# The experts' weights fetched by ScalarE's queue in sixteen pieces during the first batch, in an attention and mixture-of-experts kernel

## The chip, the core and the metric

The kernel runs on one core of a Trainium2 chip. The metric is device time in microseconds: the median of several executions of the same program with the same inputs. Engines are called TensorE (PE in the rows, its weight loads PEld), VectorE (DVE), ScalarE (ACT), GpSimd (POOL) and SyncE (SP). A name with a q (SPq, ACTq) is an engine's own sequencer, which starts DMAs.

## What is computed

One transformer layer with layer norms behind its two halves, on eight batches of 512 tokens of 128 channels, all in float32. The attention has 16 heads of 8 channels; the second half sends each token to one of eight experts with a hidden layer of 512.

```python
zn = (z - mean(z)) / sqrt(var(z) + 1e-5) * ln_w + ln_b
q, k, v = split(zn @ W_qkv + b_qkv)              # 16 heads of 8
attn = softmax(q @ k.T / sqrt(8))                # per head, 512 x 512
x = layernorm(z + z + (attn @ v) @ W_proj + b_proj)
pb = softmax(x @ gate_w + gate_b)                # 8 experts
e = argmax(pb)
y = gelu(x @ w1[e] + b1[e]) @ w2[e] + b2[e]      # w1: 8 x 128 x 512, w2: 8 x 512 x 128
out = layernorm(x + pb[e] * y)                   # per token, its one expert
```

## The kernel before

**Batches, units, quarters.** The attention of one batch is cut into four units of four heads each. A unit is again cut into four quarters (`kc`, blocks of 128 keys). For each quarter TensorE makes the scores of the four heads (L1212), ScalarE their exponentials (`exps`, L1026), and TensorE the product with the values one quarter later (`pv`, L1224). The softmax needs the maximum of each row of scores. It is found two units ahead: TensorE makes the scores once more in the other orientation (`maximum_scores`, L1205), VectorE reduces them (`maximum`, L709), GpSimd splits the maxima into three bfloat16 parts (`split_maxima`, L507), TensorE turns them into rows (`maxima_to_rows`, L1231, once per unit), ScalarE copies them out of PSUM (`copy_mrow`, L1037), and SyncE moves them by DMA into the operand of the scores (`mrow_out`, L307 to 311). The scores of a unit then come out with the maximum already subtracted, so TensorE waits at the start of each unit for these DMAs: `pe.wait_ge(mrow_in[g], MROWS * (b + 1))` (L1378).

**The order of the work** is written out by hand, one program per engine, in functions `slots` that go through the four units of a batch. Batch 0 is written out, batches 1 to 5 are a loop, batches 6 and 7 are written out again. In SyncE's `slots` (L333) each unit waits until the scores of the units before it are all there (`pair_ok`), writes zero rows (L291), loads q and k of a unit three ahead from DRAM (L300, three DMAs of 96 KB, and L303, one of 288 KB, all with repeated rows), and then waits for the copied maxima and sends them off (L308 to 310). In the first unit of a batch from batch 1 on, eight stores of a later batch's q and k parts follow (L287).

**The weights of the experts** lie in two SBUF tensors: `w1_sb` holds for each expert 512 columns of w1, 4 of b1 and 128 of b2 (`WCOLS` = 644), `w2_sb` 512 columns. SyncE starts four DMAs for them (L354 to 360) behind its `slots(0, ...)`, that is behind batch 0 and ahead of the loop over batches 1 to 5. VectorE and TensorE wait for them only ahead of the experts' stage (L893, L1443).

```python
            slots(0, True, False, True, False)
            w1e = w1_sb[:, :].rearrange("p (e c) -> p e c", e=E)
            sp.dma_start(w1e[:, :, 0:FF], w1.rearrange("e d f -> d e f"))\
              .then_inc(sm["moe_weights"], 16)
```

**ScalarE's `slots`** (L1080) goes through the quarters of each unit: in the second quarter it copies the maxima row, in each it makes two exponentials of 1024 columns, and in the third and fourth unit of a batch it also copies the projections of a later batch out of PSUM (L1054 to L1077). It starts no DMA before the padding rows of the experts' stage (`store_pads`, L238).

**The experts' stage** runs behind the attention, in tiles of 128 sorted tokens, with the weights chosen by a table. The change leaves it as it is.

Of the kernel before, what the change touches and what calls it, by code (L numbers as in the profile page):

```python
# [29 lines left out]
P = 128  # L30
B, S, D = 8, 512, 128
H, DH = 16, 8
E, FF = 8, 512
QB = S // P
# [19 lines left out]
FC = FF // P  # L54
B1 = FF
B2 = B1 + FC
WCOLS = B2 + D
# [12 lines left out]
ROUND = 1.5 * 2.0 ** 23  # L70


def build(nc, z, ln_w, ln_b, w_qk, w_v, b_qk, b_v, w_proj, b_proj, gate_w, gate_b, w1, b1t, w2, b2, out):
    ctx = ExitStack()
    with ctx:
        def sb(name, shape, dt=F32):
            return ctx.enter_context(nc.sbuf_tensor(name, shape, dt))

        def sem(name):
            return ctx.enter_context(nc.semaphore(name))  # L80
# [24 lines left out]
        w1_sb = sb("w1_sb", [P, E * WCOLS])  # L105
        w2_sb = sb("w2_sb", [P, E * FC * D])
# [94 lines left out]
        sm = {n: sem(n) for n in names}  # L201
# [10 lines left out]
        FIRST = 16 * 2  # L212
        STORE = FIRST * NG
        MROWS = 16 * PARTS
        QK_WEIGHTS, WEIGHTS, MOE_WEIGHTS = 16 * 4, 16 * 6, 16 * 4

        block = ctx.enter_context(nc.Block())

# [45 lines left out]
        def _(sp):  # L264
# [68 lines left out]
            def slots(b, first, last, later, stored):  # L333
                for g in range(NG):
                    s = NG * b + g
                    if not (last and g > 0):
                        if not (first and g == 0):
                            sp.wait_ge(sm["pair_ok"], 2 * QB * s)
                        zeros((g + 3) % NG)
                        if g == 1:  # L340
                            if first:
                                sp.wait_ge(parts_out[1], STORE)
                            else:
                                sp.wait_ge(parts_out[0], STORE * (b + 1) - FIRST)
                        load(b + (g + 3) // NG, (g + 3) % NG)
                    if not (last and g == NG - 1):
                        mrow_out(s + 1, (g + 1) % NG)
                    if g == 0 and stored:
                        sp.wait_ge(sm["later_lo"], 2 * b)
                        store_parts(b + 1, 0, range(NG), parts_out[0])  # L350

            slots(0, True, False, True, False)
            w1e = w1_sb[:, :].rearrange("p (e c) -> p e c", e=E)
            sp.dma_start(w1e[:, :, 0:FF], w1.rearrange("e d f -> d e f"))\  # L354
              .then_inc(sm["moe_weights"], 16)
            sp.dma_start(w2_sb[:, :].rearrange("p (e c d) -> p (e c) d", e=E, d=D),
                         w2.rearrange("e (c f) d -> f (e c) d", f=P)).then_inc(sm["moe_weights"], 16)
            sp.dma_start(w1e[:, :, B1:B2], b1t).then_inc(sm["moe_weights"], 16)
            sp.dma_start(w1e[:, :, B2:WCOLS], b2.rearrange("(o e) d -> o e d", o=1).to_broadcast([P, E, D]))\
              .then_inc(sm["moe_weights"], 16)  # L360
            with sp.Fori(1, B - 2) as b:
                slots(b, False, False, True, True)
            slots(B - 2, False, False, False, True)
# [618 lines left out]
        def _(act):  # L982
# [37 lines left out]
            def exps(s, kc, jp):  # L1020
                n = 2 * QB * s + 2 * kc + jp
                act.wait_ge(sm["pair_ok"], n + 1)
                if not (isinstance(s, int) and s == 0 and kc < 2):
                    act.wait_ge(sm["pv_ok"], QB * s + kc - 1)
                k = GRP * (kc % 2) + 2 * jp
                A.activation(probs[:, k:k + 2, :], ps[:, 2 * jp:2 * jp + 2, :], ACT.Exp, scale=SCALE)\  # L1026
                 .then_inc(sm["exp_ok"], 1)

            def copy_pv(s, g, b=None):
                act.wait_ge(sm["pv_ok"], QB * (s + 1))  # L1030
                if g == 0 and b is not None:
                    act.wait_ge(sm["tr_ok"], QB * b)
                A.activation(oT[:, g, :], ps[:, 6, :], ACT.Copy).then_inc(sm["pv_copied"], 1)  # L1033

            def copy_mrow(v):
                act.wait_ge(sm["mT_ok"], v + 1)
                A.activation(mrow[:, :], ps[0:PARTS * GRP, MISC, :], ACT.Copy).then_inc(sm["mrow_ok"], 1)  # L1037

            def copy_oT(ob, qb):
                act.wait_ge(sm["oT_ok"], QB * ob + qb + 1)  # L1040
                bank, oT_ = (4 + qb, x1T[:, P * qb:P * (qb + 1)]) if is_last(ob) else (MISC, oT_sb[:, :])
                A.activation(oT_, ps[:, bank, 0:P], ACT.Copy).then_inc(sm["oT_copied"], 1)

            def copy_x1T(ob):
                act.wait_ge(sm["x1T_ok"], ob + 1)
                A.activation(x1T[:, :], ps[:, MISC, :], ACT.Copy).then_inc(sm["x1T_copied"], 1)
# [5 lines left out]
            def later_znT(a):  # L1052
                act.wait_ge(sm["later_zT"], a + 1)
                A.activation(znT[:, 0, :], ps[:, MISC, :], ACT.Identity, bias=ln_bc[:, 0:1],  # L1054
                             scale=ln_wc[:, 0:1]).then_inc(sm["later_znT"], 1)

            def later_copy(a, side, first):
                act.wait_ge(sm[("later_q", "later_k")[side]], a + 1)
                if side == 0 and not first:
                    act.wait_ge(sm["later_rest"], 2 * a)  # L1060
                A.activation(rest[:, 0, side], ps[:, MISC, :], ACT.Identity, bias=b_qkc[:, side:side + 1])\
                 .then_inc(sm["later_qk_copied"], 1)

            def later_his(a):
                act.wait_ge(parts_out[0], STORE * (a + 1) - FIRST)
                for side in range(2):
                    act.wait_ge(sm["later_qk_copied"], 2 * a + side + 1)
                    A.activation(parts[:, 0, side, 0], rest[:, 0, side], ACT.Copy).then_inc(sm["later_hi"], 1)

            def later_mids(a):  # L1070
                for side in range(2):
                    act.wait_ge(sm["later_rest"], 2 * a + side + 1)
                    A.activation(parts[:, 0, side, 1], rest[:, 1, side], ACT.Copy).then_inc(sm["later_mid"], 1)

            def later_values(a):
                act.wait_ge(sm["later_v"], a + 1)
                A.activation(v_all[:, bass.ds(QB * (a + 2), QB), :].rearrange("p c d -> p (c d)"),  # L1077
                             ps[:, MISC, :], ACT.Copy).then_inc(pr["v_all_ok"][0], 1)

            def slots(b, first, last, later):  # L1080
                for g in range(NG):
                    s = NG * b + g
                    for kc in range(QB):
                        if kc == 1 and not (last and g == NG - 1):
                            act.wait_ge(mrow_in[g], MROWS * (b + 1))
                            copy_mrow(s + 1)
                        exps(s, kc, 0)
                        if not first:
                            if (g, kc) in PROJECT_AT:
                                copy_oT(b - 1, PROJECT_AT[g, kc])  # L1090
                            if (g, kc) == (3, 1):
                                copy_x1T(b - 1)
                        exps(s, kc, 1)
                        if later:
                            if (g, kc) == (2, 2):
                                later_znT(b)
                            if (g, kc) == (2, 3):
                                later_copy(b, 0, first)
                            if (g, kc) == (3, 0):
                                later_copy(b, 1, first)  # L1100
                            if (g, kc) == (3, 1):
                                later_his(b)
                            if (g, kc) == (3, 2):
                                later_values(b)
                            if (g, kc) == (3, 3):
                                later_mids(b)
                        if kc == 0 and not (first and g == 0):
                            copy_pv(s - 1, (g - 1) % NG, None if first else b)
                        if not first and (g, kc) == (3, 2):
                            gate_exp(b - 1)  # L1110

            copy_mrow(0)
            slots(0, True, False, True)
            with act.Fori(1, B - 2) as b:
                slots(b, False, False, True)
            slots(B - 2, False, False, False)
# [376 lines left out]


_INS = ["z", "ln_w", "ln_b", "w_qk", "w_v", "b_qk", "b_v", "w_proj", "b_proj", "gate_w", "gate_b",
        "w1", "b1t", "w2", "b2"]


# [29 lines left out]
```

## Time and profile before

| | us |
|---|---|
| median of 3 timed runs | 625.6 (625.16 to 626.72) |
| span of the profiled execution, first to last instruction | 623.9 |
| TensorE busy in it | 544.2 (87%) |
| VectorE busy | 455.1 (73%) |
| ScalarE busy | 398.0 (64%) |
| GpSimd busy | 262.7 (42%) |

The profile is of one execution, which is not one of the timed ones; nothing but its span is known of its time. Busy times count compute instructions; a sequencer that starts a DMA or waits does not count as busy. Matmuls are pipelined and their ends are modelled. The granted clock is TensorE's, as a share of 2.4 GHz (0.50 is 1.2 GHz). The DMA share is the mean busy share of the core's 16 DMA engines, and can read slightly over 1.

### The profile page before, as it was taken

What the parts mean: (1) busy time and instruction counts of PE and PEld (TensorE: products, weight loads), DVE (VectorE), ACT (ScalarE), POOL (GpSimd) and SP (SyncE); (2) the same over time, 40 slices, a digit from 0 to 9 for tenths busy, and PEclk for the clock granted to TensorE, in tenths of its full rate; (3) what the DMA queues carried; (4) which work ended last, traced back from release to release, by engine and by line L of the source; (5) the groups of instructions that cost most, each with busy time, mean ns of one, the idle gap of its engine ahead of it and who ended that gap; (6) DMA issues with size and microseconds to landing.
All of it is one profiled execution on the core that took longest, in us unless ns stands there. A gap on an engine that the chain in (4) does not pass through costs nothing.

```text
span 623.9 us, 12254 instructions
## 1 busy us (share of the span) xinstructions
PE 544.2 (87%) x3353; PEld 255.5 (41%) x3354; DVE 455.1 (73%) x1069; ACT 398.0 (64%) x662; POOL 262.7 (42%) x534
## 2 busy tenths in 40 slices
PE   3458999959999999999999999999999943999960
PEld 1212223323434344343434334433333233999950
DVE  8568887938788878878887887888786143777750
ACT  2302677737877786777678677767667812788850
POOL 6300322223555436455633644522240433277774
PEclk9855999979999999999999999999999965999995
DMA  6313113831131113112211411131110003121200
GB/s 158 81 57 106 45 52 104 252 105 50 46 90 58 46 41 115 53 49 67 80 42 39 116 54 52 53 98 41 43 55 2 0 18 86 37 70 56 63 35 15
DMA packets 32495, 40.96 MB, mean 66 GB/s; under 512 B 6158, under 2 KB 24769, under 8 KB 32460
## 3 DMA queue, kind: packets, MB, share of 16 engines
q1 hardware_dynamic: 29612, 36.05, 19.1%
q0 software_dynamic: 2272, 4.24, 2.0%
q8 instruction: 15, 0.25, 0.2%
q10 hardware_dynamic: 576, 0.27, 0.1%
q14 instruction: 20, 0.16, 0.1%
HBM read 28.64 MB, written 11.51 MB: 64 GB/s over the span
## 4 chain that ended last, share of the span: by engine, by line
PE 69%; DMA 7%; DVE 7%; issue 6%; POOL 5%; SPq 3%; ACT 2%; POOLq 0%; DVEq 0%; ACTq 0%
PE ps L1224 19%; PE ps L1205 19%; PE ps L1212 16%; DVE negm L709 3%; DMA out<-oT,out_number 2%; PE ps L1242 2%; PE ps L1462 2%; PE ps L1301 2%; PE ps L1231 1%; PE ps L1471 1%; POOL out L613 1%; PE ps L1272 1%; DMA ks<-k_parts 1%; DMA k_parts<-parts 1%; POOL frstd L601 1%
## 5 line engine op out<-in xcount | busy, mean ns | idle before, releaser
L709 DVE TENSOR_REDUCE negm<-ps 128x1 f32<-128x512 f32 x480 | 315.0, 688 | 75.8 <-PE ps L1205 74.1
L1026 ACT ACTIVATE probs<-ps 128x1024 f32<-128x1024 f32 x256 | 252.2, 1021 | 116.5 <-PE ps L1212 115.6
L1205 PE MATMUL ps<-ks,qs 96*128 96x512 bf16 x480 | 184.5, 389 | 12.7 <-DMA qs<-mrow 7.1
L1212 PE MATMUL ps<-qs,ks 96*128 96x512 bf16 x512 | 154.3, 385 | 0.2
L1224 PE MATMUL ps<-probs,vs 128*32 128x512 f32 x1024 | 137.3, 608 | 0.2 <-ACT probs L1026 0.2
L1205 PEld LDWEIGHTS ps<-ks,qs 96*128 96x128 bf16 x480 | 46.2, 98 | 169.7 <-DVE negm L709 141.4
L507 POOL CAST negm_p<-negm 128x16 bf16<-128x16 f32 x32 | 6.2, 195 | 148.1 <-DVE negm L709 121.8
L1212 PEld LDWEIGHTS ps<-qs,ks 96*128 96x128 bf16 x512 | 49.7, 99 | 44.9 <-ACT probs L1026 5.0
L1136 ACT ACTIVATE rest<-ps,probs 128x128 f32<-128x128 f32 x156 | 44.9, 381 | 12.5 <-PE ps L1462 12.3
L613 POOL DMA_INDIRECT out<-oT,out_number x36 | 37.2, 1033 | 15.6 <-issue 11.1
L1462 PE MATMUL ps<-rest,probs 128*128 128x128 f32 x312 | 42.8, 282 | 0.3 <-issue 0.3
L1471 PE MATMUL ps<-w_sb,rest 128*128 x312 | 41.4, 275 | 1.2 <-DVE rest L915 1.2
L1462 PEld LDWEIGHTS ps<-rest,probs 128*128 128x128 f32 x312 | 39.3, 198 | 0.5 <-issue 0.5
L1471 PEld LDWEIGHTS ps<-w_sb,rest 128*128 128x128 f32 x312 | 38.0, 192 | 1.4 <-issue 1.4
L1224 PEld LDWEIGHTS ps<-probs,vs 128*32 128x32 f32 x1024 | 20.2, 108 | 37.7 <-issue 26.8
L1037 ACT ACTIVATE mrow<-ps 12x512 bf16<-12x512 f32 x32 | 18.6, 583 | 23.6 <-PE ps L1231 22.9
L546 POOL DMA_INDIRECT routed<-y_sb,slot x28 | 28.2, 1007 | 10.2 <-issue 6.6
L902 DVE COPY probs<-w_sb 128x644 f32 x39 | 20.3, 523 | 13.3 <-issue 9.1
L1415 PE MATMUL ps<-ks,qs 96*128 96x512 bf16 x32 | 15.2, 626 | 12.9 <-DMA ks<-k_parts 12.5
L1033 ACT ACTIVATE oT<-ps 128x512 f32<-128x512 f32 x32 | 19.1, 598 | 9.6 <-PE ps L1224 9.5
L451 POOL COPY vs<-v_all 128x128 f32<-128x128 f32 x32 | 9.1, 289 | 38.0 <-PE ps L1224 38.0
L823 DVE TENSOR_REDUCE negm<-ps 128x2 f32<-128x1024 f32 x16 | 18.4, 1219 | 8.3 <-PE ps L1415 8.3
(177 smaller groups left out, 610.9 us busy)
## 6 DMA issues: line engine op xcount, KB each, us to landing
qs<-q_parts SPq DMA_DIRECT2D x96, 96.0 KB
ks<-k_parts SPq DMA_DIRECT2D x32, 288.0 KB
q_parts<-parts SPq DMA_DIRECT2D x32, 96.0 KB, 2.3
k_parts<-parts SPq DMA_DIRECT2D x32, 96.0 KB, 2.4
probs<-routed SPq DMA_DIRECT2D x39, 65.0 KB, 1.8
x_sb<-z SPq DMA_DIRECT2D x8, 256.0 KB, 5.4
w_sb<-w SPq DMA_DIRECT2D x1, 2048.0 KB, 9.6
qs<-mrow SPq DMA_DIRECT2D x96, 4.0 KB
```

The source lines that it names most:

```text
L546: pool.indirect_dma_start(routed[:, :], bass.IndirectOffsetOnAxis(ap=slot[:, ob % 2, t:t + 1], axis=0), rows_of(ob)[:, t, :], None).then_i ...
L613: pool.indirect_dma_start(out[:, :], bass.IndirectOffsetOnAxis(ap=out_number[:, h, k:k + 1].bitcast(U32), axis=0), final[:, h, k, :], None ...
L709: V.tensor_reduce(negm[:, par, qb, j:j + 1], ps[:, 4 + qb % 2, :], AX.X, ALU.max, negate=True)\
L902: V.tensor_copy(chosen[:, k % GROUP, :], w1_sb[:, bass.ds(e * WCOLS, WCOLS)])\
L1026: A.activation(probs[:, k:k + 2, :], ps[:, 2 * jp:2 * jp + 2, :], ACT.Exp, scale=SCALE)\
L1033: A.activation(oT[:, g, :], ps[:, 6, :], ACT.Copy).then_inc(sm["pv_copied"], 1)
L1136: last = A.activation(hidT[:, k % 2, P * c:P * (c + 1)], ps[:, 1 + k % 2, P * c:P * (c + 1)], ACT.Gelu, bias=chosen[:, k % GROUP, B1 + c:B ...
L1205: T.matmul(ps[:, 4 + qb % 2, :], qs[:, g, j, P * qb:P * (qb + 1)], ks[:, g, j, :], start=True, stop=True).then_inc(sm["max_ok"], 1)
L1212: last = T.matmul(ps[:, j, :], ks[:, g, j, P * kc:P * (kc + 1)], qs[:, g, j, :], start=True, stop=True)
L1224: last = T.matmul(ps[HW * j:HW * (j + 1), 6, :], vs[:, g, kc, j, :], probs[:, GRP * (kc % 2) + j, :], start=(kc == 0), stop=(kc == QB - 1))
L1462: last = T.matmul(ps[:, 1 + k % 2, P * c:P * (c + 1)], chosen[:, k % GROUP, P * c:P * (c + 1)], xT[:, k % 2, :], start=True, stop=True)
L1471: last = T.matmul(ps[:, 4 + k % 2, 0:D], hidT[:, k % 2, P * c:P * (c + 1)], w2_sb[:, bass.ds(e * (FC * D) + c * D, D)], start=(c == 0), st ...
```

## The change

In the input arrays, w1 and b1 of all experts are put side by side as they lie in `w1_sb` (128 rows of 8 x 516), and w2 is turned into 128 rows of 8 x 512 as in `w2_sb`. SyncE's four DMAs go. In batch 0, ScalarE starts one DMA at the head of each of the sixteen quarters: 128 rows of 2064 bytes (w1 and b1 of one expert) and 128 rows of 2048 bytes (its w2) in turn. Behind batch 0 it starts one more for b2 of all experts, in the form that SyncE's had. The count that VectorE and TensorE wait for goes from 4 to 17 DMAs.

```diff
--- before.py
+++ after.py
@@ -70,7 +70,7 @@
 ROUND = 1.5 * 2.0 ** 23
 
 
-def build(nc, z, ln_w, ln_b, w_qk, w_v, b_qk, b_v, w_proj, b_proj, gate_w, gate_b, w1, b1t, w2, b2, out):
+def build(nc, z, ln_w, ln_b, w_qk, w_v, b_qk, b_v, w_proj, b_proj, gate_w, gate_b, w1b, w2, b2, out):
     ctx = ExitStack()
     with ctx:
         def sb(name, shape, dt=F32):
@@ -212,7 +212,7 @@
         FIRST = 16 * 2
         STORE = FIRST * NG
         MROWS = 16 * PARTS
-        QK_WEIGHTS, WEIGHTS, MOE_WEIGHTS = 16 * 4, 16 * 6, 16 * 4
+        QK_WEIGHTS, WEIGHTS, MOE_WEIGHTS = 16 * 4, 16 * 6, 16 * (2 * E + 1)
 
         block = ctx.enter_context(nc.Block())
 
@@ -350,14 +350,6 @@
                         store_parts(b + 1, 0, range(NG), parts_out[0])
 
             slots(0, True, False, True, False)
-            w1e = w1_sb[:, :].rearrange("p (e c) -> p e c", e=E)
-            sp.dma_start(w1e[:, :, 0:FF], w1.rearrange("e d f -> d e f"))\
-              .then_inc(sm["moe_weights"], 16)
-            sp.dma_start(w2_sb[:, :].rearrange("p (e c d) -> p (e c) d", e=E, d=D),
-                         w2.rearrange("e (c f) d -> f (e c) d", f=P)).then_inc(sm["moe_weights"], 16)
-            sp.dma_start(w1e[:, :, B1:B2], b1t).then_inc(sm["moe_weights"], 16)
-            sp.dma_start(w1e[:, :, B2:WCOLS], b2.rearrange("(o e) d -> o e d", o=1).to_broadcast([P, E, D]))\
-              .then_inc(sm["moe_weights"], 16)
             with sp.Fori(1, B - 2) as b:
                 slots(b, False, False, True, True)
             slots(B - 2, False, False, False, True)
@@ -1077,10 +1069,26 @@
                 A.activation(v_all[:, bass.ds(QB * (a + 2), QB), :].rearrange("p c d -> p (c d)"),
                              ps[:, MISC, :], ACT.Copy).then_inc(pr["v_all_ok"][0], 1)
 
+            def load_expert(e, half_):
+
+                if half_ == 0:
+                    act.dma_start(w1_sb[:, WCOLS * e:WCOLS * e + B2], w1b[:, B2 * e:B2 * (e + 1)])\
+                       .then_inc(sm["moe_weights"], 16)
+                else:
+                    act.dma_start(w2_sb[:, FC * D * e:FC * D * (e + 1)], w2[:, FC * D * e:FC * D * (e + 1)])\
+                       .then_inc(sm["moe_weights"], 16)
+
+            def load_b2():
+                w1e = w1_sb[:, :].rearrange("p (e c) -> p e c", e=E)
+                act.dma_start(w1e[:, :, B2:WCOLS], b2.rearrange("(o e) d -> o e d", o=1).to_broadcast([P, E, D]))\
+                   .then_inc(sm["moe_weights"], 16)
+
             def slots(b, first, last, later):
                 for g in range(NG):
                     s = NG * b + g
                     for kc in range(QB):
+                        if first:
+                            load_expert((QB * g + kc) // 2, kc % 2)
                         if kc == 1 and not (last and g == NG - 1):
                             act.wait_ge(mrow_in[g], MROWS * (b + 1))
                             copy_mrow(s + 1)
@@ -1111,6 +1119,7 @@
 
             copy_mrow(0)
             slots(0, True, False, True)
+            load_b2()
             with act.Fori(1, B - 2) as b:
                 slots(b, False, False, True)
             slots(B - 2, False, False, False)
@@ -1493,7 +1502,7 @@
 
 
 _INS = ["z", "ln_w", "ln_b", "w_qk", "w_v", "b_qk", "b_v", "w_proj", "b_proj", "gate_w", "gate_b",
-        "w1", "b1t", "w2", "b2"]
+        "w1b", "w2", "b2"]
 
 
 def kernel(**inputs):
@@ -1514,8 +1523,10 @@
         "w_qk": w_qkv[:, qk], "w_v": w_qkv[:, 2 * D:], "b_qk": b_qkv[qk], "b_v": b_qkv[2 * D:],
         "w_proj": given("L0_attn_W_proj"), "b_proj": given("L0_attn_b_proj"),
         "gate_w": given("L0_ffn_gate_w"), "gate_b": given("L0_ffn_gate_b"),
-        "w1": given("L0_ffn_w1"), "b1t": given("L0_ffn_b1").reshape(E, FC, P).transpose(2, 0, 1),
-        "w2": given("L0_ffn_w2"), "b2": given("L0_ffn_b2"),
+        "w1b": np.concatenate([given("L0_ffn_w1").transpose(1, 0, 2),
+                               given("L0_ffn_b1").reshape(E, FC, P).transpose(2, 0, 1)], axis=2).reshape(P, E * B2),
+        "w2": given("L0_ffn_w2").reshape(E, FC, P, D).transpose(2, 0, 1, 3).reshape(P, E * FC * D),
+        "b2": given("L0_ffn_b2"),
     }
     arrays = {n: np.ascontiguousarray(arrays[n]) for n in _INS}
     nc = bacc.Bacc("TRN2", target_bir_lowering=False, num_devices=1)
```

## Rows read from the trace of the kernel before

**Rows 1.** The page: TensorE busy, and the granted clock in 40 slices
```profile
PE 544.2 (87%) x3353; PEld 255.5 (41%) x3354; DVE 455.1 (73%) x1069; ACT 398.0 (64%) x662; POOL 262.7 (42%) x534
...
PEclk9855999979999999999999999999999965999995
```

**Rows 2.** View by windows: us, then busy by engine, granted clock, DMA share, GB/s
```profile
114.44:137.30 22.86, 15.71 (x86) 6.34 (x85) 12.55 (x24) 9.05 (x11) 2.03 (x7) 0.85 0.57 150
179.07:192.58 13.51, 13.51 (x86) 5.55 (x85) 12.37 (x24) 8.94 (x11) 8.22 (x20) 1.00 0.43 123
114.44:179.07 64.63, 57.34 (x337) 22.70 (x336) 46.22 (x90) 41.69 (x55) 21.15 (x46) 0.95 0.28 82
179.07:234.33 55.26, 55.12 (x337) 21.93 (x337) 46.01 (x90) 41.58 (x55) 27.33 (x59) 1.00 0.20 64
124.65:131.79 7.14, 0.00 (x1) 0.01 (x1) 0.21 (x1) 0.00 (x0) 0.64 (x3) 0.84 0.62 163
131.79:137.30 5.51, 5.51 (x21) 2.15 (x21) 2.62 (x5) 2.23 (x3) 0.15 (x1) 0.59 0.13 38
```

**Rows 3.** TensorE's timeline at the stop; in brackets the idle time and releaser
```profile
131.79 0.61 PE L1205 MATMUL ps<-ks,qs 96*128 96x512 bf16 x1 [7.15 <-DMA qs<-mrow]
```

**Rows 4.** The chain of waits, in order of time: start, us, what
```profile
125.46 6.20 DMA qs<-mrow
```

**Rows 5.** SyncE's timeline: its DMA issues, start and us
```profile
6.70 5.08 SPq L269 DMA_DIRECT2D x_sb<-z  x6
...
104.28 0.45 SPq L354 DMA_DIRECT2D w_sb<-w  x1
...
105.84 11.53 SPq L358 DMA_DIRECT2D w_sb<-b1t  x1
117.42 1.75 SPq L359 DMA_DIRECT2D w_sb<-b  x1
119.41 0.87 SPq L291 DMA_DIRECT2D qs<-zero_rows  x1
...
124.07 1.96 SPq L310 DMA_DIRECT2D qs<-mrow  x3
```

**Rows 6.** ScalarE's timeline in batch 0, and the copy of the late maxima row
```profile
74.57 0.59 ACT L1037 ACTIVATE mrow<-ps 12x512 bf16<-12x512 f32 x1
75.27 1.94 ACT L1026 ACTIVATE probs<-ps 128x1024 f32<-128x1024 f32 x2
78.09 1.99 ACT L1026 ACTIVATE probs<-ps 128x1024 f32<-128x1024 f32 x2 [0.89 <-PE ps L1212]
...
114.87 0.59 ACT L1037 ACTIVATE mrow<-ps 12x512 bf16<-12x512 f32 x1
```

**Rows 7.** The view of line 238: ns of one, least, median and most
```profile
L238 ACTq DMA_DIRECT2D routed<-pad_row x4: 359/364/415, 515.0 to 517.6; - x4
```

**Rows 8.** View by windows, columns as in rows 2: units 0 to 4
```profile
55.66:71.15 15.49, 15.21 (x60) 4.16 (x61) 11.22 (x21) 8.56 (x9) 0.75 (x4) 0.71 0.12 41
71.15:83.31 12.16, 11.88 (x72) 3.37 (x68) 10.72 (x24) 8.98 (x10) 7.80 (x13) 1.00 0.14 51
83.31:97.40 14.09, 13.77 (x80) 4.38 (x76) 12.15 (x29) 10.28 (x12) 1.25 (x6) 1.00 0.14 46
97.40:110.77 13.37, 13.23 (x81) 4.93 (x78) 10.74 (x21) 10.61 (x14) 3.26 (x7) 1.00 0.49 167
110.77:124.65 13.88, 13.70 (x85) 5.05 (x81) 12.46 (x27) 10.10 (x13) 3.50 (x8) 1.00 0.85 237
```

**Rows 9.** View by windows, columns as in rows 2: the DMA engines' share
```profile
71.40:80.20 8.80, 8.66 (x52) 2.50 (x51) 7.76 (x16) 7.00 (x8) 6.63 (x13) 1.00 0.19 68
...
81.40:83.40 2.00, 2.00 (x13) 0.50 (x14) 1.91 (x4) 1.82 (x2) 0.00 (x0) 1.00 0.00 0
...
94.10:96.40 2.30, 2.30 (x9) 0.87 (x8) 2.19 (x4) 1.83 (x3) 0.00 (x0) 1.00 0.00 1
...
106.00:121.00 15.00, 14.82 (x94) 5.48 (x92) 12.95 (x27) 11.63 (x15) 4.27 (x8) 1.00 0.97 294
```

## The prediction

> **What bounds the kernel now.** I read the page first: TensorE is busy for 87% of the span, and its granted clock is near 1.0 over the long middle, except for a dip in the ninth slice of forty, about 125 to 140 us (others stand at the start and near the end) [rows 1]. So the attention stage is a TensorE pipeline, and what interests here is that dip. The view by windows, cut at the start of the same matmul of neighbouring batches (the turning of the maxima into rows, L1231, once per unit of four heads), shows the pipeline's regularity: batch 2 takes 55.26 us from that mark to the next, batch 1 64.63. Unit by unit the difference lies in one place: the first unit of batch 1 takes 22.86 us and that of batch 2 13.51, both with 86 matmul records [rows 2]. Batch 1 carries 9.4 us that no later batch has (64.63 - 55.26 = 9.37; 22.86 - 13.51 = 9.35).
>
> TensorE's timeline says what those are: it stands for 7.15 us until a matmul of L1205 at 131.79, and what it waited for is the DMA qs<-mrow, the row of maxima of the unit that comes next [rows 3]. The remaining 9.35 - 7.14 = 2.2 us come behind it: from 131.79 to 137.30 the granted clock averages 0.59, where it was 1.0 before the stop [rows 2]. The chain of waits has the same thing: 6.20 us of that DMA on the way, from 125.46 [rows 4].
>
> SyncE's timeline says why it was late. The four loads of the experts' weights stand in its program between batch 0 and batch 1. The first is issued at 104.28, the third keeps the queue busy from 105.84 for 11.53 us, the fourth for 1.75, and only at 119.41 does SyncE come to the next unit's zero rows and loads, and at 124.07 to the maxima [rows 5]. ScalarE had copied those maxima by 114.87 + 0.59 = 115.46 [rows 6]: SyncE was 8.6 us behind. And the DMA engines were full: 0.97 busy at 294 GB/s from 106 to 121 [rows 9].
>
> **The change part by part.** *Removed from SyncE*: four issues, 104.28 to 119.2. After it the queue stands free at 104.3, and waits for unit 4's start (about 110) like at every other unit: zero rows, three q loads, one k load, then the maxima row as soon as it is copied, at about 115.5, and not 124.07. The row is needed at 124.65, where TensorE now begins to stand [rows 2]. What is late next? In the batches after, the same seam with the same units, plus the stores that the loop has there too, passes in 13.51 us without a stop, so I take the whole 9.4 us as gained, clock and all: with no stop there is no dip.
>
> *Added to ScalarE, sixteen issues*, one at the head of each quarter of a unit in batch 0, plus one (b2) after it. The price of one: 0.36 us for the four stores that ScalarE itself issues later (L238, 128 rows each) [rows 7], 0.45 for the first weight load as SyncE issued it [rows 5]; upwards 0.85, the mean of six 256 KB loads issued one behind another at the kernel's start, 5.08 us together, and 1.75 or even 11.53 behind a full queue [rows 5]. I take 0.45, the row nearest in kind (a weight load on a queue that isn't full): a piece of about 260 KB needs 0.89 us at 294 GB/s and the next comes 3 us later, so the queue should not fill. Four per unit are 1.8 us. ScalarE is busy 8.56 of 15.49, 8.98 of 12.16, 10.28 of 14.09 and 10.61 of 13.37 us in the units of batch 0, so it has 6.9, 3.2, 3.8 and 2.8 us free [rows 8]. The free time lies mostly where an issue stands, at the head of a quarter, before scores are ready (0.89 us at 78.09). The tight place is the second quarter of a unit, where the maxima row's copy at 74.57 and the exponentials at 75.27 follow with no gap [rows 6]: there an issue makes both 0.45 us late, and the gap of 0.89 in the next quarter takes up that and its own issue. TensorE uses these exponentials a quarter later. What queues behind an issue on ScalarE is just this: the copy, the exponentials, in units 2 and 3 the projections' copies, for which TensorE's next small matmuls wait. Cost: 0, with up to 0.8 us if an issue takes 0.85 (3.4 us against 2.8 and 3.2 free). The b2 issue at about 112 stands before unit 4's exponentials; with 0.45 to 1.75 us against 13.88 - 10.10 = 3.8 us free in that unit [rows 8], also 0. The first piece goes out right behind the copy of the very first maxima row, before unit 0 begins at 55.66 and ScalarE has scores to work on.
>
> *Moved bytes.* The 4 MB now travel beside batch 0's own loads. These look slow and narrow: a unit's load runs from 71.40 to 80.20 at a share of 0.19, as much as 3 of 16 engines, and is gone by 81.40; unit 2 begins at 83.31. The next one is over by 94.10, its unit begins at 97.40 [rows 8, 9]. The maxima row waits in the same queue behind the load. If the load really sits on three engines, and each piece takes them for 0.89 us, then the two or three pieces that fall within 8.8 us make the row 1.8 to 2.7 us later, against 2 to 2.9 us of slack before unit 2 and 3.3 before unit 3. If it is spread over all sixteen, nothing happens at all. I take 0.5 us (most of it before unit 2), the upper end being all four pieces in the load, 3.6 us, with 0.7 taken for landing: 1.4 before unit 2, 1.0 before unit 3 and, with the same slack, 1.0 before unit 4, 3.4 in all. b2's 512 KB (1.8 us at 294 GB/s) fall beside unit 4's load: issued some 10 us earlier than now, it is over at about 120, so that the row has more than 2 us left before 124.65.
>
> *The new layout* takes the strided rows and 16-byte pieces of b1 out of the loads; its gain lies in SyncE's queue and is in the 9.4 already. The wait for the weights, some 400 us later, is passed either way. The experts' stage reads the same tiles: 0.
>
> Sum: -9.4 + 0.5 + 0 = -8.9 us. The profiled execution spans 623.9 us and is not among the timed ones, whose median is 625.6 (1.7 more, for what lies around the span and for the difference between executions); I take the difference off the median: 616.7.
>
> **The rivals.** *Contention in batch 0 (slower than forecast).* What stops TensorE is a maxima row that lands late [rows 3], and another engine's queue need not keep the weights' bytes out of its way: the DMA engines were full [rows 9]. Its price by the rows above is up to 3.4 us on the full gain's 616.2: 619.6. For it: the share of 0.19 so flat over 8.8 us. Against it: the slack. (The Trainium skill, DMA: Bandwidth & Descriptors, section Issuing engines are not separate DMA queues, says that what ScalarE or SyncE starts runs on the same 16 engines and interleaves, and that starting from several engines saves only the issuing time; by that rule the bytes are not out of the way on the other queue, and the estimate is this rival's 619.6. The trace before shows issuing and bytes together at the seam, not the two apart.)
>
> *ScalarE's issues are not covered.* If an issue holds ScalarE and TensorE waits for all of it, 17 x 0.45 = 7.7 us are given back: 623.9; at 0.36 it is 6.1 and 622.3. Against it are the free times per unit [rows 8].
>
> *The stop stays.* If the maxima were late for another reason at that seam, such as the first pass of SyncE's loop, 625.6. Against it: SyncE's queue is seen busy for the whole of the 8.6 us [rows 5].
>
> *Slower than before: ScalarE blocked on its queue.* Each issue then takes what SyncE's fourth load took, 1.75 us: 17 x 1.75 = 29.8, less the 6.9 + 3.2 + 3.8 + 2.8 = 16.7 us free in batch 0, is 13.1 us on the path, less 9.4: +3.7, 629.3. It decides from (9.4 + 16.7) / 17 = 1.5 us per issue. For it: the six loads at the start already average 0.85. Against it: those and the fourth load stood behind megabytes, a piece behind none.
>
> **How the numbers follow.** Forecast 0.70, contention 0.16, uncovered issues 0.06 (half of it within 0.3%, which is 1.9 us and about what a measurement of this kernel can tell from no change), stop stays 0.03, blocked queue 0.05. Faster: 0.70 + 0.16 + 0.03 = 0.89; same 0.03 + 0.03 = 0.06; slower 0.05. The range runs from the full gain on the fastest of the runs (625.16 - 9.4, and half a microsecond for the spread: 615.2) to contention at its upper end with the 0.8 us of issues (616.2 + 3.4 + 0.8 = 620.4).
>
> **What would show it.** In the profile after, the first unit of batch 1 takes about 13.5 us and the granted clock stays at 1.0 there; SyncE issues the maxima at about 115.5; sixteen issues on ScalarE of 0.35 to 0.5 us; batch 0 from 55.66 to about 111.3 (now 110.77). Contention would show as waits of TensorE for qs<-mrow at the start of units 2 and 3; uncovered issues as TensorE's waits for ScalarE's exponentials, with batch 0 as a whole longer. The prediction is wrong if batch 0 grows by more than 4.2 us, or if the seam keeps a stop.

## The result, and the profile after

The changed kernel takes 616.46 us (median of 4, 616.08 to 616.63), the kernel before beside it 626.16 (625.16 to 627.54): a ratio of 0.9843, 95% interval 0.9827 to 0.9859. That is 9.7 us less. The profiled spans differ by 623.9 - 614.7 = 9.2.

The page of the changed kernel, as far as it answers to [rows 1], with the two DMA queues that it also lists (q10 is ScalarE's):

```profile
PE 542.8 (88%) x3353; PEld 255.8 (42%) x3354; DVE 454.5 (74%) x1069; ACT 397.6 (65%) x662; POOL 262.2 (43%) x534
...
PEclk9855899999999999999999999999999975999995
...
q1 hardware_dynamic: 25452, 31.31, 16.9%
q10 hardware_dynamic: 3920, 5.00, 2.9%
```

The dip in the ninth slice is gone. ScalarE's queue carries 5.00 MB, which is the 4.7 MB of weights with b2 on top of the padding rows. The view by windows, cut at the same mark as in [rows 2] (the turning of the maxima into rows, which is line 1240 now), with batch 0 as a whole first:

```profile
59.12:114.48 55.36, 54.17 (x289) 16.82 (x289) 45.88 (x97) 39.93 (x49) 14.59 (x31) 0.95 0.42 126
114.48:127.98 13.50, 13.50 (x85) 5.54 (x84) 12.38 (x24) 8.94 (x11) 2.02 (x7) 1.00 0.38 106
114.48:169.76 55.28, 55.14 (x337) 21.91 (x336) 46.05 (x90) 41.56 (x55) 21.14 (x46) 1.00 0.19 60
```

The first unit of batch 1 takes 13.50 us, where it took 22.86, at a granted clock of 1.00; batch 1 takes 55.28 in place of 64.63. Batch 0, from its first mark to its last, takes 55.36 us; in the kernel before the same view gives 55.28 (59.16 to 114.44). So sixteen DMAs more on ScalarE and 4 MB more on the DMA engines cost batch 0 0.08 us in these two executions, and from mark to mark each of its four intervals agrees within 0.07 us. SyncE's timeline, for [rows 5]:

```profile
102.35 1.92 SPq L310 DMA_DIRECT2D qs<-mrow  x3
109.69 0.79 SPq L291 DMA_DIRECT2D qs<-zero_rows  x1
...
115.52 1.94 SPq L310 DMA_DIRECT2D qs<-mrow  x3
117.75 0.35 SPq L287 DMA_DIRECT2D q_parts<-parts  x1
```

Behind the maxima of unit 4 SyncE is free, and sends those of unit 5 at 115.52 (it was 124.07). ScalarE's timeline in unit 1, for [rows 6], with its sequencer's issues between the activations:

```profile
73.93 0.60 ACT L1025 ACTIVATE oT<-ps 128x512 f32<-128x512 f32 x1
73.94 0.33 ACTq L1078 DMA_DIRECT2D w_sb<-w  x1
74.61 0.59 ACT L1029 ACTIVATE mrow<-ps 12x512 bf16<-12x512 f32 x1
75.30 1.02 ACT L1018 ACTIVATE probs<-ps 128x1024 f32<-128x1024 f32 x1
75.95 0.33 ACTq L1075 DMA_DIRECT2D w_sb<-w1b  x1
76.22 1.02 ACT L1018 ACTIVATE probs<-ps 128x1024 f32<-128x1024 f32 x1
78.13 1.98 ACT L1018 ACTIVATE probs<-ps 128x1024 f32<-128x1024 f32 x2 [0.89 <-PE ps L1221]
```

Every activation stands within 0.04 us of where it stood before (74.57, 75.27 and 78.09). The issue at 75.95 runs while the exponentials begun at 75.30 are still being computed: the sequencer is ahead of the engine. The view of the two lines gives what one issue takes:

```profile
L1075 ACTq DMA_DIRECT2D w_sb<-w1b x8: 334/334/403, 47.4 to 103.0; - x8
```

```profile
L1078 ACTq DMA_DIRECT2D w_sb<-w x8: 334/334/344, 58.4 to 107.1; - x8
```

### The profile page after: what moved, and what is told of

Read it like the earlier page. It is cut to its first block, busy times and chain, and to the rows that moved or that the text cites. A ratio compares the mean times of both kernels' runs of the same rounds, so it can differ in the third digit from the quotient of the medians.

```text
span 614.7 us, 12266 instructions
## 1 busy us (share of the span) xinstructions
PE 542.8 (88%) x3353; PEld 255.8 (42%) x3354; DVE 454.5 (74%) x1069; ACT 397.6 (65%) x662; POOL 262.2 (43%) x534
## 2 busy tenths in 40 slices
DMA packets 31679, 40.96 MB, mean 67 GB/s; under 512 B 5342, under 2 KB 23953, under 8 KB 31644
## 4 chain that ended last, share of the span: by engine, by line
PE 78%; DVE 5%; DMA 5%; issue 3%; POOL 3%; ACT 2%; SPq 2%; POOLq 0%; ACTq 0%; DVEq 0%
PE ps L1233 20%; PE ps L1214 20%; PE ps L1221 16%; PE ps L1471 6%; PE ps L1480 5%; DVE negm L701 3%; PE ps L1251 2%; PE ps L1310 2%; PE ps L1240 2%; PE ps L1281 1%; DMA ks<-k_parts 1%; DMA k_parts<-parts 1%; PE ps L1268 1%; DMA qs<-mrow 1%; PE ps L1315 1%
## 5 line engine op out<-in xcount | busy, mean ns | idle before, releaser
L474 POOL TENSOR_TENSOR rest<-rest,parts 128x512 f32<-128x512 f32 x12 | 13.6, 1155 | 23.3 <-ACT parts L1060 23.3
```

## The experiments

The runs with a ratio were timed beside the kernel before on the same chip. Each is an edit of the changed kernel unless it says otherwise.

**Layout alone.** ScalarE's DMAs are taken out, and SyncE fetches the newly laid out weights at the old place:

```diff
             slots(0, True, False, True, False)
+            w1e = w1_sb[:, :].rearrange("p (e c) -> p e c", e=E)
+            sp.dma_start(w1e[:, :, 0:B2], w1b.rearrange("p (e c) -> p e c", e=E)).then_inc(sm["moe_weights"], 16)
+            sp.dma_start(w2_sb[:, :].rearrange("p (e c) -> p e c", e=E), w2.rearrange("p (e c) -> p e c", e=E))\
+              .then_inc(sm["moe_weights"], 16)
+            sp.dma_start(w1e[:, :, B2:WCOLS], b2.rearrange("(o e) d -> o e d", o=1).to_broadcast([P, E, D]))\
+              .then_inc(sm["moe_weights"], 16)
             with sp.Fori(1, B - 2) as b:
```

> The weights in the new layout, but by SyncE at the old place between batch 0 and batch 1, in three DMAs. My theory, that the maxima row lands late because it queues behind the weights' bytes: about 13 us of bytes still stand ahead of unit 4's load (8.8 us) and the row, so the row lands near 128 and TensorE, which needs it at 124.65, stops 3 to 4 us: 619.5 to 621. Rival, that only SyncE's blocked issuing (11.5 us at the third DMA) mattered: the layout alone takes the block away, no stop, 616 to 617. Rival, that the layout is worth nothing: 626.

Measured: 621.51 us (616.8 to 623.5 in 5 runs), ratio 0.9904 (0.9865 to 0.9943). The profile is of the slowest of the five. SyncE's timeline, then TensorE's at the stop, then the windows of that unit:

```profile
104.57 0.66 SPq L354 DMA_DIRECT2D w_sb<-w1b  x1
105.27 0.65 SPq L355 DMA_DIRECT2D w_sb<-w  x1
105.97 0.42 SPq L357 DMA_DIRECT2D w_sb<-b  x1
109.96 1.40 SPq L291 DMA_DIRECT2D qs<-zero_rows  x1
...
117.33 1.97 SPq L310 DMA_DIRECT2D qs<-mrow  x3
```

```profile
128.01 0.60 PE L1217 MATMUL ps<-ks,qs 96*128 96x512 bf16 x1 [3.06 <-DMA qs<-mrow]
```

```profile
114.75:134.14 19.39, 16.33 (x85) 6.33 (x84) 12.55 (x24) 9.04 (x11) 2.02 (x7) 0.82 0.50 158
128.01:134.14 6.13, 6.13 (x20) 2.14 (x20) 2.62 (x5) 2.23 (x3) 0.15 (x1) 0.53 0.13 42
```

No issue holds SyncE any more (0.42 to 0.66 us each), and the maxima go out at 117.33, within 2 us of the changed kernel. Still TensorE stops for 3.06 us for them: the row is issued, but the bytes ahead of it in the queue are not yet moved. The trace's records of DMA packets show it: unit 4's load, 144 packets of 4 KB, runs from 118.71 to 126.87 behind the weights, where the changed kernel has it from 112.53 to 120.84. The stop's tail is the clock: 0.53 granted until 134.14, and the unit takes 19.39 us, 5.9 more than 13.50, of which 3.06 are the stop itself. So the layout removes the held issue and, by the medians, half of the damage (626.14 - 621.51 = 4.6 us of 9.7). The runs spread over 6.7 us, so how much is left differs between executions. That fits a row that lands at the edge of its due time, but only the slowest execution has a profile, and this is not shown.

**The pieces by SyncE.** The same sixteen pieces in batch 0, four behind each unit's maxima row in SyncE's program, b2 behind batch 0:

```diff
                         mrow_out(s + 1, (g + 1) % NG)
+                    if first:
+                        for n in range(QB * g, QB * (g + 1)):
+                            load_expert(n // 2, n % 2)      # now on SyncE
```

> The sixteen pieces in batch 0 as in the changed kernel, but by SyncE, four in a row behind the maxima row of each unit, and b2 behind batch 0. My theory, that the spreading over batch 0 is the gain and not the queue: four pieces take 3.5 us of the 4 us in which SyncE's queue has nothing to move, so 616 to 617.5, no stop at the first unit of batch 1. Rival, that ScalarE's own queue is what counts: rows and loads are late again behind the pieces in the one queue, stops in several units, 619 to 624.

Measured: 616.76 us, ratio 0.9848 (0.9831 to 0.9864); a second time, beside the changed kernel on one chip, 616.32 against 615.25. The view by windows shows batch 0 and the first unit of batch 1:

```profile
58.71:114.06 55.35, 54.17 (x289) 16.76 (x288) 45.87 (x97) 39.94 (x49) 14.61 (x31) 0.95 0.42 130
114.06:127.56 13.50, 13.50 (x85) 5.54 (x84) 12.37 (x24) 8.94 (x11) 2.03 (x7) 1.00 0.38 107
```

55.35 and 13.50 us, as in the changed kernel. So with the bytes spread over batch 0 the queue does not show in the time. It shows in the slack: by the DMA records unit 1's load ends at 80.6 here, where the pieces stand behind it in its own queue, and at 82.33 in the changed kernel, where they move beside it (80.24 in the kernel before).

**All DMAs of ScalarE behind batch 0.** The sixteen calls move from the quarters to the place of `load_b2`:

```diff
             slots(0, True, False, True)
+            for n in range(2 * E):
+                load_expert(n // 2, n % 2)
             load_b2()
```

> All seventeen DMAs by ScalarE, but in a row behind batch 0. My theory, that bytes in flight beside unit 4's load hold it up on its few engines: each of the load's packets (54 on an engine) lets one of the weights' go first, the load takes 13 us in place of 8.8, the row lands near 126 to 128 against 124.65, a stop of 1.5 to 3.5 us: 618 to 620, with the issues running ahead of ScalarE's activations. Rival, that only the issuing on SyncE's queue mattered: 616 to 617. Rival, that ScalarE is held by its full queue: its exponentials stop for over 5 us, 621 or more.

Measured: 628.64 us, ratio 1.0043 (1.0026 to 1.0059): slower than before. ScalarE's timeline, its issues 1, 9, 15, 16 and 17 and the exponentials that follow, and then TensorE's:

```profile
109.89 0.40 ACTq L1075 DMA_DIRECT2D w_sb<-w1b  x1
...
114.41 0.85 ACTq L1075 DMA_DIRECT2D w_sb<-w1b  x1
...
118.33 2.37 ACTq L1075 DMA_DIRECT2D w_sb<-w1b  x1
120.72 2.73 ACTq L1078 DMA_DIRECT2D w_sb<-w  x1
123.48 0.46 ACTq L1083 DMA_DIRECT2D w_sb<-b  x1
124.23 1.94 ACT L1018 ACTIVATE probs<-ps 128x1024 f32<-128x1024 f32 x2 [12.03 <-issue]
```

```profile
125.31 1.03 PE L1221 MATMUL ps<-qs,ks 96*128 96x512 bf16 x2 [9.94 <-ACT probs L1018]
```

My theory fell here, and the rival of a held ScalarE came true. I had the issues run ahead of the activations; the first fourteen take 0.40 to 0.85 us and the next two over 2.3, 14 us together, and the exponentials of unit 4 stand behind them in ScalarE's order. TensorE stops for 9.94 us, now for ScalarE. The other half of the theory, that the load is held up beside the weights, holds and was sized too small: by the DMA records unit 4's load takes from 113.98 to 130.68, 16.7 us where I had 13.

**The four old DMAs by ScalarE.** The kernel before, with `act.dma_start` in place of `sp.dma_start`, the four calls standing behind ScalarE's `slots(0, ...)`:

> The kernel before, its four DMAs in the old layout, only issued by ScalarE behind batch 0 in place of SyncE. My theory, that a queue is held while earlier descriptors drain, whichever engine owns it: ScalarE stands for about 11 us at the third DMA, the exponentials of unit 4 wait, TensorE stops 8 to 11 us: 624 to 629. Rival, that moving the issues to the other queue is what gains: 616 to 618. Between: 619 to 622, if the block falls on time that ScalarE has free.

Measured: 638.74 us, ratio 1.0193 (1.0176 to 1.021), beyond what I had expected. ScalarE's timeline, then TensorE's:

```profile
110.47 0.46 ACTq L1107 DMA_DIRECT2D w_sb<-w  x1
...
112.03 20.04 ACTq L1111 DMA_DIRECT2D w_sb<-b1t  x1
...
132.11 1.69 ACTq L1112 DMA_DIRECT2D w_sb<-b  x1
134.09 1.94 ACT L1018 ACTIVATE probs<-ps 128x1024 f32<-128x1024 f32 x2 [21.30 <-issue]
```

```profile
135.17 1.03 PE L1212 MATMUL ps<-qs,ks 96*128 96x512 bf16 x2 [19.22 <-ACT probs L1018]
```

The third DMA holds ScalarE for 20.04 us (it held SyncE for 11.53 [rows 5]), and the DMA records fit a queue that drains more slowly: the weights' 2 KB packets end at 135.05 (120.50 before), with unit 4's load moving beside them from 116.16 to 131.44, and in both runs the hold ends some 3 us before the last of them. TensorE stops for 19.22.

**Twice as dense.** Two pieces at the head of each quarter of units 1 and 2, none in units 0 and 3:

```diff
-                        if first:
-                            load_expert((QB * g + kc) // 2, kc % 2)
+                        if first and g in (1, 2):
+                            for half_ in range(2):
+                                load_expert(QB * (g - 1) + kc, half_)
```

> The changed kernel with its pieces twice as dense: two at the head of each quarter of units 1 and 2, none in units 0 and 3. My theory, that a unit's load sits on three engines' worth and each piece costs it its time: unit 1's load, which with the change ends near 82.2 (80.3 before it), ends near 84 to 84.5, the row is needed at 83.31, a stop of 1 to 1.5 us before unit 2 and 0.5 to 1 before unit 3: 618 to 619. Rival, that the load is spread over all engines and the pieces don't touch it: 616 to 617, and no wait for qs<-mrow there. Rival, that ScalarE's issues begin to be held at this density: over 620, with TensorE waiting for the exponentials.

Measured: 620.74 us, ratio 0.9933 (0.9907 to 0.9958). TensorE's timeline at the start of unit 2, and the windows of the units around it:

```profile
86.18 0.61 PE L1215 MATMUL ps<-ks,qs 96*128 96x512 bf16 x1 [2.55 <-DMA qs<-mrow]
```

```profile
74.02:91.69 17.67, 14.84 (x70) 3.80 (x69) 11.51 (x24) 9.23 (x11) 7.94 (x14) 0.82 0.54 165
91.69:105.89 14.20, 14.06 (x78) 4.91 (x77) 12.16 (x25) 10.41 (x13) 0.84 (x4) 0.98 0.53 153
```

TensorE waits 2.55 us for the maxima row ahead of unit 2, and the clock falls (0.82 over the unit): 17.67 us where the changed kernel has 12.89. Ahead of unit 3 there is no stop. The direction is my theory's, the stop is larger than I had it and in one unit instead of two. So the contention of the forecast is real, and the changed kernel stands below it by less than a factor of two in density.

**The pieces in the old layout.** ScalarE's sixteen pieces in batch 0 from the arrays as they were: w1 without b1, w2 in runs of 512 bytes, and b1 in a DMA of its own:

```diff
-act.dma_start(w1_sb[:, WCOLS * e:WCOLS * e + B2], w1b[:, B2 * e:B2 * (e + 1)])
+act.dma_start(w1_sb[:, WCOLS * e:WCOLS * e + FF], w1[e])
...
-act.dma_start(w2_sb[:, FC * D * e:FC * D * (e + 1)], w2[:, FC * D * e:FC * D * (e + 1)])
+act.dma_start(w2_sb[:, FC * D * e:FC * D * (e + 1)].rearrange("p (c d) -> p c d", d=D),
+              w2[e].rearrange("(c f) d -> f c d", f=P))
```

> The changed kernel with the arrays as before: sixteen pieces by ScalarE in batch 0, but w1 and b1 apart and w2 in 512-byte runs, and a separate DMA for b1 (1024 runs of 16 bytes) ahead of the one for b2 behind batch 0. My theory, that when and how the pieces are spread is the change and the layout does nothing for it: 616 to 617.5. Rival, that the short runs make each piece hold ScalarE or the engines longer: 618 to 622, with stops in batch 0 or, from b1, at unit 4.

Measured: 614.78 us, ratio 0.9831 (0.98 to 0.9862). That is 1.7 us below the changed kernel's first runs, so both ran again, five rounds on one chip:

> The changed kernel once more, beside the next two on one chip, as the measure for them: 615 to 617. If the difference of 1.7 us to the kernel with the old layout comes from when the granted clock first rises (about 64 us there, about 61 in that kernel's profile), it shows in the interval from the first to the second turning of maxima, 15 us or 13, and varies from run to run of the same program.

> The sixteen pieces in the old layout once more. My theory, that the layout does nothing: within 2 us of the changed kernel's time on the same chip, either way, the difference in the first unit's clock alone. Rival, that the old layout is really better: 1.5 us or more below it again, with an interval that excludes no difference.

> The sixteen pieces by SyncE once more. My theory, that the queue doesn't matter when the pieces are spread: within 2 us of the changed kernel on the same chip. Rival, that ScalarE's queue is worth something: 2 us or more above it.

Measured: the changed kernel 615.25 (ratio 0.9823, 0.9807 to 0.9839), the old layout 615.71 (0.9828, 0.9813 to 0.9844), SyncE 616.32 (0.9834, 0.9815 to 0.9854). The three intervals overlap, and the layout has no difference left. Two views show what makes a microsecond or two: the interval between the first two marks, in the changed kernel's first profile and in its second:

```profile
59.12:74.12 15.00, 14.72 (x69) 4.06 (x69) 11.98 (x26) 8.86 (x11) 0.99 (x5) 0.81 0.38 111
```

```profile
58.57:71.52 12.95, 12.51 (x70) 3.64 (x69) 11.73 (x26) 8.76 (x11) 0.99 (x5) 0.98 0.42 130
```

15.00 and 12.95 us of the same program, with the clock at 0.81 and 0.98: in some executions it rises earlier in unit 0.

**Three DMAs by ScalarE behind batch 0.** The three DMAs of the first experiment, on ScalarE's queue:

```diff
             slots(0, True, False, True)
+            w1e = w1_sb[:, :].rearrange("p (e c) -> p e c", e=E)
+            act.dma_start(w1e[:, :, 0:B2], w1b.rearrange("p (e c) -> p e c", e=E)).then_inc(sm["moe_weights"], 16)
+            act.dma_start(w2_sb[:, :].rearrange("p (e c) -> p e c", e=E), w2.rearrange("p (e c) -> p e c", e=E))\
+              .then_inc(sm["moe_weights"], 16)
             load_b2()
```

> The weights in the new layout in three DMAs (w1 with b1, w2, b2) by ScalarE behind batch 0. In the run with three DMAs by SyncE no issue took over 0.7 us there. My theory, that the number of DMAs in a queue is what held ScalarE in the run with seventeen: here ScalarE issues in 2 us and isn't held, and what is left is the bytes beside unit 4's load, whose 54 packets an engine each wait for one of the weights': the row lands near 126, a stop of 1 to 3 us: 618 to 620. Rival, that the bytes queued hold ScalarE whatever their number of DMAs: a stop for the exponentials of 8 us or more, 626 or more. Rival, that two queues don't disturb each other: 616 to 617.

Measured: 629.05 us, ratio 1.0061 (1.0041 to 1.0081). ScalarE's timeline, SyncE's, TensorE's, and the page's line of packets:

```profile
109.60 0.66 ACTq L1121 DMA_DIRECT2D w_sb<-w1b  x1
...
110.30 0.67 ACTq L1122 DMA_DIRECT2D w_sb<-w  x1
...
111.00 0.45 ACTq L1083 DMA_DIRECT2D w_sb<-b  x1
...
111.86 1.94 ACT L1018 ACTIVATE probs<-ps 128x1024 f32<-128x1024 f32 x2
```

```profile
110.58 2.66 SPq L300 DMA_DIRECT2D qs<-q_parts  x3
113.35 0.74 SPq L303 DMA_DIRECT2D ks<-k_parts  x1
115.41 1.94 SPq L310 DMA_DIRECT2D qs<-mrow  x3
```

```profile
134.15 0.61 PE L1216 MATMUL ps<-ks,qs 96*128 96x512 bf16 x1 [9.58 <-DMA qs<-mrow]
```

```profile
DMA packets 30559, 40.96 MB, mean 65 GB/s; under 512 B 5118, under 2 KB 23729, under 8 KB 30396
```

Half of the theory holds: ScalarE isn't held (0.45 to 0.67 us an issue), its exponentials go on at 111.86, and SyncE sends the row at 115.41, earlier than in the changed kernel. But the row lands only at 134, and TensorE stops for 9.58 us, where I had 1 to 3. The same three DMAs on SyncE's own queue, where they go first, cost 3.06. What I had sized too small is how long the load takes beside another queue's bytes. By the DMA records unit 4's load runs from 114.70 to 132.96, 18.3 us, where it takes 8.3 in the changed kernel, whose load moves alone but for b2 at its start.

The size of the packets looks like the smaller part of this. In this run 30559 - 30396 = 163 packets are of 8 KB or more, and in the changed kernel 31679 - 31644 = 35. The 128 more are w2's 2 MB in packets of 16 KB, 0.62 to 1.07 us each in the records. The load's 4 KB packets start at 18 to 20 in a microsecond when they move alone, at 7 to 12 from 115 to 124 us, while 2 KB packets of the weights still move, and at 3 to 6 from 124 to 130, when of w1 and w2 only 16 KB packets are left. But in the run with seventeen DMAs, whose weights move in 2 KB packets throughout, the load takes 16.7 us. So most of the delay comes with small packets too; by this comparison the large ones add 1.6 us, and no run isolates them. (The Trainium skill, DMA: Bandwidth & Descriptors, section Queues, rings and completion order, states that each DMA engine goes round the queues that have work, one packet at a turn. The load's 7 to 12 packets in a microsecond beside the weights, against 18 to 20 alone, agree with that.)

## Why the prediction came out

*The stop and its tail.* Forecast: 9.4 us, all of it gone, because the same seam passes without a stop in later batches. Measured: 22.86 - 13.50 = 9.36 us in that unit. This is the whole of the gain, and its cause is shown from several sides: bytes alone ahead of the row bring 3.06 us of stop and the dip of the clock back (layout alone), bytes beside the load bring 9.58 (three DMAs), a held issue on the other queue brings 9.94 or 19.22.

*SyncE's queue.* Forecast: the maxima at about 115.5, not 124.07. Measured 115.52.

*ScalarE's issues.* Forecast: 0.45 us each, at no cost because of free time between activations. Measured: 0.33 and no cost. The cost was right, but not the way to it: the prediction puts each issue in line with the activations, so that the copy and the exponentials of a second quarter come 0.45 us late; in the trace they come within 0.04 us of their old times, as the issue runs while an activation is computed. The condition that I gave, a queue that isn't full, is what it rests on: with the same DMAs in a row the issues took up to 2.73 us, and the gain turned into a loss. The rival that was slower than before, ScalarE blocked on its queue, is what the change would have been with its DMAs behind batch 0.

*Contention in batch 0.* Forecast: 0.5 us, most of it ahead of unit 2. Measured: batch 0 is 0.08 us longer, unit 4 begins at 110.81 (forecast 111.3, before 110.77), and no unit from 1 on waits for its row. This is the term that was mis-sized, by 0.4 us. The delay itself came as forecast: unit 1's load ends at 82.33 in place of 80.24, 2.1 us later (forecast 1.8 to 2.7 for two or three pieces). But unit 2 begins at 83.34, as before, so the slack took all of it, with at most a microsecond to spare. That a load on few engines is what gives way is borne out at twice the density: there the load ends at 84.36 and TensorE stops for 2.55 us. In the profile, unit 0's first scores at 55.62 are put down to the maxima row where they were put down to VectorE before, at 55.66, and the load ahead of that row ends at 53.82, not 52.91. So the first piece seems to have used up that slack too, at no cost.

*The Trainium skill's rule* (DMA: Bandwidth & Descriptors, section Issuing engines are not separate DMA queues: what several engines start runs on the same 16 DMA engines) gave 619.6 by itself. The load of unit 1, 2.1 us later beside ScalarE's pieces, agrees with the rule. Measured is 616.46 all the same, as the slack took up the delay. At the seam behind batch 0, where the slack is too small for all the weights, the same bytes cost more from ScalarE's queue than from SyncE's own: 9.58 us of stop against 3.06.

*The new layout* was given nothing of its own beyond SyncE's held issue. With spread pieces it gives nothing (615.71 against 615.25).

The sum, 8.9 us, was short of the measured 9.7 by the 0.4 of contention; the rest is within what executions differ by (the kernel before had a median of 626.16 beside the changed one, and 625.6 when the forecast was made). That 616.7 came within 0.3 us of 616.46 is thus in part luck.

## What to carry to other kernels

A transfer that nobody waits for can still stop a kernel, through what stands behind it: in its queue's order, in its issuing engine's order and in the turns of the DMA engines. Fetch it in pieces at a rate that leaves the due transfers their slack, in a stage that has both DMA time and an issuing sequencer to spare; moving it to another engine's queue in one block can be worse than leaving it, since an engine that computes can be held along with its queue, and since the due load then shares the DMA engines with the block. When a short stop ends, look at the granted clock behind it: here 7.14 us of standing cost 9.36.

## What the runs showed of the hardware that I had not expected

Seventeen DMAs in a row held ScalarE's sequencer (up to 2.73 us for one) though each alone takes 0.33; the same bytes in three DMAs did not (0.45 to 0.67). What fills the queue, the number of DMAs or of their packets, stays open. Bulk bytes in another queue stretch a small load that is due: 16.7 us beside 2 KB packets and 18.3 with 16 KB packets among them, against 8.3 without, and the same three DMAs cost 9.58 us of stop beside the load and 3.06 ahead of it in its own queue. And of one program, executions differ by 2 us in unit 0 by when the clock rises.
